# A two-layer graph network with expert FFNs: neighbour sums by node modulo 128, edges sorted by relation, and half of the relational gathers moved beside the relation table

### Which function is being tuned?

```python
x = x + segment_sum((LN(x) @ W)[src], dst) + bias              # layer 1: plain neighbour sum
x = x + LN(moe_top2(LN(x)) + LN(x)) * gamma + beta             # layer 2: FFN, one routing for all rows, 2 of 8 experts
h_all = einsum('ni,rio->nro', LN(x), W_rel)                    # layer 3: all 20 relations of all nodes
x = x + relu(segment_sum(h_all[src, edge_type] * edge_weight, dst))
H = gelu(LN(x) @ W1 + b1)                                      # layer 4: FFN, one expert per row
probs = softmax(H @ Wg + bg)
x = x + probs[argmax] * (H @ Wd[argmax] + bd[argmax])
```

### What was edited?

- A group's one-hot is by node modulo 128 and no longer within a tile. The sum of a group goes to two neighbouring tiles in two adds, each multiplied by a mask of rows (from the first node's row on, before it). A further window is needed only where a group spans 128 nodes or more. The accumulators have one more tile.
- The first sum's gathers run in a loop, with indices copied by ScalarE into a slot per group.
- Each edge is packed into four 32-bit words with the relation on top (VectorE, in the first sum). During the FFN VectorE sorts runs of 32 edges by relation in 15 compare stages and unpacks them. Class k of 8 holds the edges 4k to 4k+3 of every run, so a block of 1024 edges is eight gathers, one per class.
- During the relation table GpSimd gathers classes 0 to 3, in batches of four gathers, each as soon as the pairs of relations that it needs are stored, and SyncE writes the rows to DRAM in the order in which they will be used. The table's weight loads, heads and stores move to ScalarE, the weight rests from GpSimd to VectorE.
- The second sum gathers classes 4 to 7 only and reads the others back with one plain transfer per block.

```diff
+NBLK = NG // 2
+CLASSES, EARLY = 8, 4
+BATCH = 4
+RUN = 32
+COMPARES = [(block, block >> d) for block in (2, 4, 8, 16, 32) for d in range(1, block.bit_length())]
...
 # first sum, GpSimd
-                for g in range(NG):
-                    if g >= RING:
-                        pool.wait_ge(s_sumT, g - RING + 1)
-                        pool.wait_ge(s_used, g - RING + 1)
-                    for j in range(CH):
...
+                with pool.Fori(0, passes) as it:
+                    for s in range(LAP):
+                        pool.wait_ge(s_idx, it * LAP + s + 1)
+                        pool.sem_inc(s_pool_turn, 1)
+                        for j in range(CH):
+                            nc.gpsimd.indirect_dma_start(
+                                out=ring[:, s % RING, j, :], out_offset=None, in_=xn_d,
+                                in_offset=bass.IndirectOffsetOnAxis(ap=idx_slot[:, s % RING, j:j + 1], axis=0),
+                            ).then_inc(s_got[s % RING], 16)
 # both sums, VectorE
-                def add(w, b):
-                    return nc.vector.tensor_tensor(acc[:, ds(w, 1), :], acc[:, ds(w, 1), :],
-                                                   bank[b][:, None, 0:D], ALU.add)
+                def add(w, g, b):
+                    for i, rows in enumerate((from_first, before_first)):
+                        last = nc.vector.scalar_tensor_tensor(
+                            out=acc[:, ds(w + i, 1), :], in0=bank[b][:, None, 0:D], scalar=rows[:, ds(g, 1)],
+                            in1=acc[:, ds(w + i, 1), :], op0=ALU.mult, op1=ALU.add)
+                    return last
 # FFN, VectorE: one compare stage; four stages in each of the first chunks, the unpacking in the last
+                def compare(n):
+                    block, far = COMPARES[n]
+                    of, to = keys[n % 2].bitcast(F32), keys[1 - n % 2].bitcast(F32)
+                    dve.wait_ge(s_compared, sum(4 if block < RUN else 2 for block, _ in COMPARES[:n]))
...
+                        for up in range(2):
+                            for h in range(2):
+                                nc.vector.tensor_tensor(half(to, up, h), half(of, up, 0), half(of, up, 1),
+                                                        (ALU.min, ALU.max)[h ^ up]).then_inc(s_compared, 1)
...
+                    if c < len(STAGES_OF):
+                        for n in range(*STAGES_OF[c]):
+                            compare(n)
+                    else:
+                        unpack()
 # relation table, SyncE and GpSimd
+                for b in range(EARLY * NB):
+                    i = b % SLOTS
+                    sp.wait_ge(s_got[i], 16 * BATCH * (b // SLOTS + 1))
+                    sp.dma_start(early_d[b], rows[:, i, :, :].rearrange("p i d -> p (i d)")).then_inc(s_put[i], 16)
...
+                for b in range(EARLY * NB):
+                    i, (j, g) = b % SLOTS, divmod(b * BATCH, NBLK)
+                    pairs = pool.value_load(pairs_i[0:1, b:b + 1], min_val=1, max_val=PAIRS)
+                    if b >= SLOTS:
+                        pool.wait_ge(s_put[i], 16 * (b // SLOTS))
+                    pool.wait_ge(s_pair, pairs)
+                    pool.sem_inc(s_pool_turn, 1)
+                    for n in range(BATCH):
+                        nc.gpsimd.indirect_dma_start(
+                            out=rows[:, i, n, :].bitcast(I32), out_offset=None, in_=rel_rows,
+                            in_offset=bass.IndirectOffsetOnAxis(ap=srcrel_i[:, j, g + n:g + n + 1], axis=0),
+                        ).then_inc(s_got[i], 16)
 # relation table, ScalarE
+                def store(it, m):
+                    h, w = divmod(m, NT)
+                    n = P if w < NT - 1 else LAST
+                    act.wait_ge(s_copied[m % 2], copied(it, m))
+                    act.dma_start(rel_d[w * P:w * P + n, ds((it * 2 + h) * (2 * D), 2 * D)],
+                                  stage[0:n, m % STAGES, :].bitcast(I32)).then_inc(s_out[m % STAGES], 16)
+                def stored(q):
+                    for s in range(STAGES):
+                        act.wait_ge(s_out[s], 16 * (NT // STAGES) * q)
+                    act.sem_inc(s_pair, 1)
 # second sum, SyncE, GpSimd and TensorE
+                for h in range(NBLK):
+                    if h >= EARLY_SLOTS:
+                        sp.wait_ge(s_sum, h - EARLY_SLOTS + 1)
+                        sp.wait_ge(s_used, h - EARLY_SLOTS + 1)
+                    sp.dma_start(early_ring[:, h % EARLY_SLOTS], early_rows[h // BATCH, h % BATCH])\
+                        .then_inc(s_back[h % EARLY_SLOTS], 16)
...
+                for h in range(NBLK):
+                    if h >= LATE_SLOTS:
+                        pool.wait_ge(s_sum, h - LATE_SLOTS + 1)
+                        pool.wait_ge(s_used, h - LATE_SLOTS + 1)
+                    for k in range(LATE):
+                        nc.gpsimd.indirect_dma_start(
+                            out=late_ring[:, h % LATE_SLOTS, k, :].bitcast(I32), out_offset=None, in_=rel_rows,
+                            in_offset=bass.IndirectOffsetOnAxis(ap=srcrel_i[:, EARLY + k, h:h + 1], axis=0),
+                        ).then_inc(s_got[h % LATE_SLOTS], 16)
...
+                def product(slot, h, b, first):
+                    for k in range(CLASSES):
+                        if first and k == 0:
+                            pe.wait_ge(s_back[h % EARLY_SLOTS], 16 * (h // EARLY_SLOTS + 1))
+                        if first and k == EARLY:
+                            pe.wait_ge(s_got[h % LATE_SLOTS], 16 * LATE * (h // LATE_SLOTS + 1))
```

More of the change, by code:

```diff
@@ L240, in front @@
     def front(own):
-        raw = own("raw", [P, 3, GE], I32)
-        ef = own("ef", [P, 4, GE])
-        SRC, SRCREL, DST, EW = range(4)
+        raw, place = late["edges"], late["place"]
+        weight = raw[:, 3, :].bitcast(F32)
+        ef, column_i = own("ef", [P, 3, GE]), own("column_i", [P, GE], I32)
+        SRC, DST, SHIFT = range(3)
+        swap, lowest = own("swap", [P, NG]), own("lowest", [P, NG])
+        lim_i, part_i, part = own("lim_i", [P, 2], I32), own("part_i", [P, 3], I32), own("part", [P, 3])
+        w128 = own("w128", [P, 1])
         row_i, number_i = own("row_i", [P, ST], I32), own("number_i", [P, 1], I32)
         lim = own("lim", [P, 2])
-        cmpr = own("cmpr", [P, 2, NT - 1])
-        tiles = own("tiles", [P, 3])
-        first_row = own("first_row", [1, NG])
         normal = own("p1_xn", [P, NT, D])
@@ L343, in _ @@
+                mine, other = (of[0:NG, 0:NG].rearrange("p (b z) -> p b z", z=2) for of in (swap, ident))
+                nc.vector.tensor_copy(mine[:, :, 0], other[:, :, 1])
+                link(nc.vector.tensor_copy(mine[:, :, 1], other[:, :, 0]))
                 link(nc.vector.tensor_reduce(lim[0:NG, 0:1], ef[0:NG, DST, :], AX.X, ALU.min))
[L344 to L347, removed]
@@ L376, in turn @@
                     last.then_inc(s_t, 1)
-                pe.wait_ge(s_cast, 3)
+                pe.wait_ge(s_cast, 1)
                 turn(SRC)
-                turn(DST)
[L381 to L393, removed]
+                pe.wait_ge(s_f, 1)
+                nc.tensor.matmul(bank[3][0:NG, 0:2], swap[0:NG, 0:NG], lim[0:NG, :], start=True, stop=True)\
+                    .then_inc(s_tab, 1)
+                pe.wait_ge(s_f, 2)
+                nc.tensor.matmul(bank[4][0:1, 0:NG], part[0:NG, 1:2], before[0:NG, 0:NG], start=True, stop=True)
+                for k in range(2):
+                    nc.tensor.matmul(bank[4][0:1, (k + 1) * NG:(k + 2) * NG], part[0:NG, k:k + 1], ident[0:NG, 0:NG],
+                                     start=True, stop=True)
+                nc.tensor.matmul(bank[5][:, 0:NG], ones[0:NG, :], lowest[0:NG, :], start=True, stop=True)\
+                    .then_inc(s_tab, 1)
+                pe.wait_ge(s_f, 3)
+                turn(DST)
             @block.scalar
@@ L495, in further_tiles @@
                             v = nc.s_assert_within(w + i + 1, 1, NT - 1, skip_runtime_bounds_check_because=
[L496 removed]
+                                                   "a group's windows end at that of its greatest destination")
                             n = before_g + i + 1
                             nc.vector.scalar_tensor_tensor(
[L499 to L501 removed]
+                                out=onehot[:, HOTS, :, :], in0=dst_rel[:, :, ds(g, 1)].to_broadcast([P, CH, P]),
+                                scalar=tile_base[:, ds(nc.s_assert_within(
+                                    i + 1, 1, NT - 1, skip_runtime_bounds_check_because="further is below NT"), 1)],
+                                in1=nodes, op0=ALU.subtract, op1=ALU.is_equal).then_inc(s_hot2, 1)
                             dve.wait_ge(s_sumT2, n)
@@ L550, in times_wg @@
                     for k in range(KD):
-                        last = nc.tensor.matmul(bank[b][:, 0:D], turned[:, slot, k, :], wg_s[:, k, :],
```

(192 more changed lines are left out.)

400 lines of the change are left out of this document (203 added, 197 removed).

### What does the profiler show before the change?

How to read it: one execution, slowest core, us unless ns; L and a number is a source line. 1 busy time by engine, 2 the same in 40 slices (tenths; PEclk the granted TensorE clock), 3 DMA queues, 4 the chain that set the end, 5 groups by cost and what they waited for, 6 DMA issues and landing times. The chain is left out here.

```text
span 2171.8 us, 29677 instructions
## 1 busy us (share of the span) xinstructions
PE 1595.2 (73%) x7856; PEld 1326.5 (61%) x7857; DVE 811.7 (37%) x2225; ACT 323.2 (15%) x662; POOL 947.1 (44%) x968
## 2 busy tenths in 40 slices
PE   1777777777659996999997566566666479449994
PEld 1766666667519985888885344444444368338883
DVE  6222222222355666222222243344343477421112
ACT  0000000000033212222221000000000057312220
POOL 3777777777530001111101777777777500221110
PEclk9999998999879998999998787888787889769997
DMA  5334333333210003555553444444433300021103
GB/s 161 115 109 119 112 113 112 113 102 102 74 39 1 0 0 136 204 199 207 196 191 146 119 124 124 129 139 124 124 105 105 92 1 0 25 96 40 41 22 130
DMA packets 113351, 222.28 MB, mean 102 GB/s; under 512 B 23099, under 2 KB 50076, under 8 KB 113111
## 3 DMA queue, kind: packets, MB, share of 16 engines
q0 software_dynamic: 44304, 121.24, 19.1%
q1 hardware_dynamic: 59752, 93.19, 12.1%
q10 hardware_dynamic: 9182, 6.72, 1.1%
HBM read 139.06 MB, written 82.02 MB: 102 GB/s over the span
## 5 line engine op out<-in xcount | busy, mean ns | idle before, releaser
L626 POOL DMA_INDIRECT hT<-rel_d,srcrel_i x416 | 403.6, 970 | 200.0 <-issue 123.8
L710 PE MATMUL bank<-hT,sum_onehot 128*128 128x256 f32 x1024 | 326.1, 482 | 222.4 <-DMA hT<-rel_d,srcrel_i 95.4
L471 POOL DMA_INDIRECT hT<-xn_d,src_i x416 | 409.7, 985 | 160.7 <-issue 118.8
L710 PEld LDWEIGHTS bank<-hT,sum_onehot 128*128 128x128 f32 x1024 | 239.4, 242 | 309.1 <-DVE sum_onehot L653 92.5
L545 PE MATMUL bank<-sum_onehot,hT 128*128 128x128 f32 x2048 | 289.5, 303 | 130.3 <-DMA hT<-xn_d,src_i 111.8
L545 PEld LDWEIGHTS bank<-sum_onehot,hT 128*128 128x128 f32 x2048 | 274.8, 215 | 160.1 <-DVE sum_onehot L481 71.0
L226 PE MATMUL bank<-p_w_h,xTh 128*128 128x512 f32 x500 | 197.1, 394 | 5.3 <-POOL p_w_l L1118 5.3
L228 PE MATMUL bank<-p_w_h,xTl 128*128 128x512 f32 x500 | 195.3, 391 | 0.0
L227 PE MATMUL bank<-p_w_l,xTh 128*128 128x512 f32 x500 | 195.2, 390 | 0.0
L1172 DVE COPY hT<-bank 128x512 f32<-128x512 f32 x125 | 86.4, 691 | 234.5 <-PE bank L228 214.4
L662 DVE TENSOR_TENSOR agg<-agg,bank 128x256 f32 x128 | 53.9, 421 | 291.9 <-PE bank L710 186.5
(11 more groups left out here) (276 smaller groups left out, 2106.3 us busy)
## 6 DMA issues: line engine op xcount, KB each, us to landing
rel_d<-hT SPq DMA_DIRECT2D x240, 256.0 KB, 2.0
wd_s<-in_L_ffn_Wd SPq DMA_DIRECT2D x8, 1024.0 KB, 6.0
hT<-xn_d,src_i POOLq DMA_INDIRECT x416, 2.7
hT<-rel_d,srcrel_i POOLq DMA_INDIRECT x416, 2.8
p_w_raw<-in_L_gnn_weight POOLq DMA_DIRECT2D x18, 256.0 KB, 4.8
sorted_d<-zeros SPq DMA_DIRECT2D x8, 514.0 KB, 3.5
se_rows<-sorted_d SPq DMA_DIRECT2D x8, 514.0 KB, 3.7
xn_d<-p_xn SPq DMA_DIRECT2D x4, 640.0 KB
```

What stands on the lines that cost most here:

```text
L471: nc.gpsimd.indirect_dma_start(out=ring[:, g % RING, j, :], out_offset=None, in_=xn_d, in_offset=bass.IndirectOffsetOnAxis(ap=src_i[:, j, ...
L626: nc.gpsimd.indirect_dma_start(out=ring[:, g % RING, j, :], out_offset=None, in_=table, in_offset=bass.IndirectOffsetOnAxis(ap=index[:, j, ...
L710: last = nc.tensor.matmul(bank[b][:, 0:D], onehot[:, slot, j, :], ring[:, s % RING, j, :], start=(j == 0), stop=(j == CH - 1))
```

### How long did it take before?

| stretch, us | stage | PE busy, us | DVE | ACT | POOL | PE clock | DMA share |
|---|---|---|---|---|---|---|---|
| 50 to 600 | first sum | 404.71 | 156.49 | 38.70 | 404.69 | 0.93 | 0.37 |
| 640 to 820 | layer-2 FFN | 160.49 | 106.39 | 45.50 | 0.00 | 0.94 | 0.04 |
| 840 to 1180 | relation table | 339.48 | 97.86 | 78.32 | 36.05 | 1.00 | 0.54 |
| 1200 to 1720 | second sum | 320.67 | 200.57 | 0.00 | 393.01 | 0.81 | 0.41 |
| 1720 to 2172 | the rest | 329.62 | 175.63 | 134.80 | 60.51 | 0.87 | 0.14 |

### What did the forecast say?

The prediction took GpSimd's gathers to pace both neighbour sums. Its terms summed as 2174 - 263 + 20 - 8 + 70 + 20 + 8 = 2021 us; it forecast 2015 us, range 1945 to 2075.

### What happened to the run time?

The edit saved 9.1% of the run time.

The kernel takes 1976.34 us (median of 4 runs, 1973.92 to 1979.38) against 2175.51 us before in the same runs: a ratio of 0.9086, 95% interval 0.907 to 0.9102. It is 199 us faster; 2015 us was forecast, with a range of 1945 to 2075. The profiled execution has a span of 1973.8 us.

What follows compares the result with a forecast made beforehand.

Steps and rivals of the forecast that it cites:

- The second sum saves 263 us by half its gathers: Second sum: GpSimd sets the pace, and 208 gathers instead of 415 take about 263 us instead of 527.
- 20 us of it are lost: Second sum: TensorE's 5 us per block equals four gathers and rows read back compete for DMA; 20 us added.
- slack under the gathers: Second sum: TensorE's 76.4 us of waits for further tiles' one-hots are hidden by the gathers.
- dropping the further windows brings 8 us there: First sum: GpSimd waits only 7.6 us on TensorE, so removing the further tiles saves about 8 us.
- The early gathers end some 415 us after the table's start, 70 us past its end: Relation table: the 208 gathers moved there end near 415 us after its start, adding 70 us.
- A start behind pair 4: Relation table: the first quarter of early gathers waits for about relation pair 4, a pair taking about 34 us.
- four quarters of 66 us: Relation table: each quarter of the early gathers costs GpSimd 66 us.
- the last quarter needs about pair 8: Relation table: the last quarter of the early gathers waits for about relation pair 8.
- Full DMA delays the stores, 20 us more: Relation table: the early gathers' reads and writes bring DMA near full share and delay stores, 20 us more.
- The sort costs 8 us in the FFN: FFN: the sort adds some 40 us to VectorE, busy 106.4 of 180 us; 8 us charged.
- The forecast's rival: Relation table: early gathers hardly overlap it, all 263 us return, reads and sort add some 30: 2204 us; slower 0.04.

### Why was the prediction right in direction and 39 us too slow?

The main cause: the second neighbour sum is paced by GpSimd, which needs about 1.25 us for every gather of 128 rows (0.95 us of its own and a gap of 0.30), and the change leaves it 208 of 416. The stage fell from 541.9 to 276.3 us. With all gathers put back into it and everything else of the change kept, it took 532.1 us and the kernel 2164.85 us, 0.9968 of the time before: without the overlap the change is worth 7 us.

- *The second sum saves 263 us by half its gathers.* Right: 255.8 us by that experiment.
- *20 us of it are lost, since TensorE needs as long per block as four gathers and the rows read back compete for DMA.* Wrong. By the forecast's own figures a block's 16 products (0.318 us each) and its four gathers (1.27 us each) both come to 5.1 us, so that the 20 us rest on no row. The products also came out shorter. The pass of 0.3 us was taken from a stage in which the granted clock was 0.81, between its levels of 1.2 and 2.4 GHz. In the kernel after TensorE idles less there, the clock was 0.92 and a product took 409 ns instead of 481; with all gathers put back, the same 832 products waited 211.0 us for gathered rows, the clock was 0.74 and a product took 528 ns. No gather of the second sum waited for products longer than the usual gap of 0.3 us, so the term was zero. Of TensorE's wait of 55.2 us for rows read back, 41.0 us were one wait from the table's last product on, 38 us of them before the second sum's first gather.
- *The further windows (one more one-hot, product and add where a group's destinations ran into the next tile) are slack under the gathers.* Nearly: with all 416 gathers the second sum was still 9.8 us shorter than before, for which the dropped windows and the larger blocks were not told apart.
- *In the first sum GpSimd waits 7.6 us on TensorE, so dropping the further windows brings 8 us there.* The stage gained 6.3 us, but not by that step. The 7.6 us are 25 waits of 0.3 us, the gap that lies between any two gathers: all gaps together came to 126.4 us before and 126.5 after. What fell is the gathers' own time, from 409.7 to 404.5 us. Before, 27 of them took over 1.2 us, and each of these started while VectorE was in an instruction with two inputs in SBUF, the memory on the chip (26 in the one-hot of a whole group, one in the adds of the bias); after, one did. That this is the cause is read from the traces and wasn't tried alone; that 8 was near 6.3 is luck.
- *The early gathers end some 415 us after the table's start, 70 us past its end.* Right: they ended 420 us after it, and the stage grew by 67.2 us. The terms behind it fit less well. A start behind pair 4 of the relations (4 times 34 us) and four quarters of 66 us give 400 us, not 415. The gathers waited twice for stored pairs, until 126 and 162 us into the stage, and never again, so the start was later than pair 4 was put at. That the last quarter needs about pair 8 never counted: a quarter takes GpSimd some 65 us and a pair about 36, so the pairs run ahead of the chain.
- *Full DMA delays the stores, 20 us more.* The mechanism was there and larger than said: the DMA share was 0.99, and the table's last copy came 41 us later than with the stores of the early rows left out. The step that failed is the addition. Table and gathers are two chains in one stage, and its end is the later one. With those stores left out the table was done 75 us before the stage ended, and the stage took 430.4 us against 429.8.
- *The sort costs 8 us in the FFN.* Measured: 9.4 us here, and 5.7 to 6.9 us in the three other kernels that sort alike. TensorE waited 4.8 us there for VectorE to read its banks, a wait that the trace before does not have. That this is the sort's doing is read from the trace and wasn't tried alone.

By terms, measured less forecast: second sum -22.6, table -22.8, first sum +1.7, FFN +1.4, the rest -2.7, together -45 us; the forecast's sum was 2021 us, and the 2015 us that were forecast are 6 below it without a reason. The two large misses are charges that came to nothing, and both pointed the same way.

The forecast's rival, that the early gathers hardly overlap the table, was the right place to look. The relations did hold the chain for 162 of 430 us. With early gathers that wait for no relation (they read rows that are ready) the stage took 411.6 us and the kernel 1951.07 us: waiting for relations costs 18 us net, because behind it the table itself sets the end, 50 us later than without early gathers, with the DMA share at 0.97 to 1.00 while they run.

The table's stores, issued by ScalarE, slowed down beside gathers issued by GpSimd and stores issued by SyncE: a 256 KB store landed in 2.1 us (median) before the early gathers ran, and in 5.3 us beside them. The Trainium skill says on the page "DMA: Bandwidth & Descriptors", section "Issuing engines are not separate DMA queues", that DMAs started by different engines run on the same 16 DMA engines and interleave, and the trace agrees. From the DMA issues of the kernel after (count, KB each, median us from issue to landing), 830 to 950 us, then 990 to 1090 us:

```profile
rel_d<-hT ACTq DMA_DIRECT2D x75, 256.0 KB, 2.1
...
rel_d<-hT ACTq DMA_DIRECT2D x59, 256.0 KB, 5.3
...
p_early_rows<-rel_d,srcrel_i POOLq DMA_INDIRECT x78, 5.1
```

### What carries over to other kernels?

When one engine's chain paces a stage, moving half of it beside another stage can be worth nearly that half, less the part that sticks out behind the other stage: here 256 us less 68. Price two chains in one stage by the later of their ends, and take a charge on the earlier one only as far as it passes the later. Before giving a charge for TensorE, ask what its clock will be when it idles less. And before counting a wait as time to be won, see whether it is longer than the gap that is there anyway.

### What did the runs show of the hardware that was not expected?

The gathers kept their pace under full DMA: from one to the next it was 1.26 us on average with the DMA share at 0.99 and 364 GB/s, and 1.27 us at a share of 0.41, when all gathers were in the second sum. Meanwhile the 256 KB stores took 5.3 instead of 2.1 us to land, and a gather 5.1 us instead of the 2.8 us of the second sum before. What the chain of gathers waits for here is GpSimd's own 0.95 us and the gap of 0.30, not the landing, so it lost nothing in a stage whose transfers were slowed.

VectorE seems to hold a gather up. The second sum clears its accumulators by one memset of 5.6 us on VectorE, and the gather issued just ahead of it took 6.87 us instead of 0.95. All five traces show it: this gather took 6.65 to 6.87 us and ended 0.9 us after the memset, about the time that a gather takes by itself. No run left the memset out. From the timeline of the kernel after:

```profile
1260.91 6.87 POOL L722 DMA_INDIRECT hT<-rel_d,srcrel_i  x1 [0.30 <-issue]
1261.28 5.61 DVE L769 MEMSET agg<- 128x6656 f32 x1 [1.33 <-issue]
...
45.72 7.08 DVE L609 TENSOR_TENSOR x_all<-x_all,bias_s 128x1280 f32<-128x1280 f32 x5
45.82 7.80 POOL L516 DMA_INDIRECT hT<-xn_d,idx_slot  x1 [0.30 <-issue]
```

The same is seen at the start of the first sum beside the adds of the bias, at 7.80 us. The Trainium skill has it on the page "GPSIMD Engine Reference", section "8. Key points", that GpSimd shares its SBUF interfaces with VectorE, with contention for VectorE instructions in a 2-port perf mode or with two SBUF inputs; these adds have two. The trace agrees in part: in the first sum before the change all 27 gathers of over 1.2 us started inside such instructions, while of 59 that started inside the masked adds after it, which read one input from PSUM, none took over 1.2 us. But before the change one gather beside the same adds of the bias took 2.38 us and the next three 0.96 to 1.10 us. The memset has no SBUF input and held its gather all the same; no run here shows in which mode it ran.
